# Softmax divided before the transpose, and values as the weights of the mix, in the block stage of a fused kernel

**Profiler page.** The page is one execution under the profiler, slowest core; times in us unless marked ns, Lnnn a source line. Parts: engine busy times, 40 slices in busy tenths (PEclk is TensorE's granted clock), DMA queues, the critical chain, the costliest instruction groups (busy, mean ns, idle before and its releaser), DMA issues. The chain is left out here.

```text
span 7747.5 us, 210128 instructions
## 1 busy us (share of the span) xinstructions
PE 6272.7 (81%) x89686; PEld 4765.5 (62%) x89701; DVE 4981.2 (64%) x18070; ACT 2827.6 (36%) x4815; POOL 833.2 (11%) x804
## 2 busy tenths in 40 slices
PE   4454569899888798988979968888888888888887
PEld 3343457677666588888867645556565556555655
DVE  6777954554548766666654467576586675775864
ACT  1221223333323411111111135555456455554553
POOL 1113500000000200000000021111110110111101
PEclk7666879999999855555579989998999999999989
DMA  1000000000000000000000000000000000000000
GB/s 33 1 0 3 1 29 1 1 1 1 1 5 1 5 4 4 4 4 4 4 23 1 6 14 2 7 6 2 10 2 2 11 2 7 6 2 10 2 2 14
DMA packets 61311, 45.99 MB, mean 6 GB/s; under 512 B 22521, under 2 KB 56125, under 8 KB 60227
## 3 DMA queue, kind: packets, MB, share of 16 engines
q1 hardware_dynamic: 60355, 32.26, 1.6%
HBM read 30.14 MB, written 2.10 MB: 4 GB/s over the span
## 5 line engine op out<-in xcount | busy, mean ns | idle before, releaser
L357 DVE TENSOR_REDUCE peak<-ps 128x8 f32<-128x1024 f32 (+1 forms) x832 | 816.6, 1023 | 261.0 <-PE ps L279 260.4
L399 ACT ACTIVATE e<-ps,H_lowT_c 77x1024 f32<-77x1024 f32 x384 | 405.6, 1105 | 261.2 <-PE ps L303 261.2
L399 ACT ACTIVATE e<-ps,H_lowT_s 128x1024 f32<-128x1024 f32 x384 | 407.0, 1111 | 249.3 <-PE ps L303 249.3
L317 PEld LDWEIGHTS ps<-e,H_vt 128*32 128x32 f32 (+1 forms) x12288 | 320.9, 112 | 256.4 <-ACT e L399 141.7
L317 PE MATMUL ps<-e,H_vt 128*32 128x128 f32 (+1 forms) x12288 | 434.5, 282 | 23.6 <-DVE xs L377 17.7
L303 PE MATMUL ps<-H_qr,H_km 32*128 32x128 f32 (+1 forms) x12288 | 426.6, 278 | 0.0
L303 PEld LDWEIGHTS ps<-H_qr,H_km 32*128 32x128 f32 (+1 forms) x12288 | 412.1, 171 | 15.5 <-issue 2.4
L2418 POOL TENSOR_TENSOR H_rstd<-H_veps,neghalf 128x4 f32<-128x4 f32 (+1 forms) x146 | 160.8, 1101 | 2120.8 <-DVE H_veps L2414 2120.8
L1950 PE MATMUL ps<-F_hp,F_encW 128*128 128x1 bf16 (+2 forms) x12288 | 363.5, 166 | 25.6 <-issue 22.4
L2112 ACT ACTIVATE F_ex<-ps,F_nm 16x77 f32<-16x77 f32 x256 | 81.3, 317 | 817.8 <-DVE F_nm L2018 817.8
L407 ACT ACTIVATE oT<-ps 128x512 f32<-128x512 f32 x416 | 248.4, 597 | 354.1 <-PE ps L317 354.1
(11 more groups left out here) (633 smaller groups left out, 14026.3 us busy)
## 6 DMA issues: line engine op xcount, KB each, us to landing
G_w<-in_L_ffn_w SPq DMA_DIRECT2D x16, 256.0 KB
H_f<-in_L_xcond_f_w SPq DMA_DIRECT2D x12, 256.0 KB
H_nw<-in_L_xcond_n_w SPq DMA_DIRECT2D x21, 128.0 KB, 2.1
A_cond<-in_cond SPq DMA_DIRECT2D x1, 2048.0 KB
out_x<-x_all SPq DMA_DIRECT2D x1, 2048.0 KB, 8.7
ctx_rows<-in_ctx SPq DMA_DIRECT2D x1, 1232.0 KB
D_wq<-in_L_xcond_attn_wq SPq DMA_DIRECT2D x2, 512.0 KB
D_wk<-in_L_xcond_attn_wk SPq DMA_DIRECT2D x2, 512.0 KB
```

The source lines that it names most:

```text
L317: last = nc.tensor.matmul(ps[PAD_COLS * s:PAD_COLS * (s + 1), FLAT, r * S:(r + 1) * S], vt_of(u)[0:keys, QUAD * r + s, :], e[0:keys, half, ...
L357: last = nc.vector.tensor_reduce(peak[:, HL * half:HL * (half + 1)], view, AX.X, ALU.max, negate=True)
L399: nc.scalar.activation(e[0:keys, half, :], ps[0:keys, AGAIN[half]:AGAIN[half] + 2, :].rearrange("p b t -> p (b t)"), ACT.Exp, bias=low(u) ...
```

**Timings so far.**

| what | value |
| --- | --- |
| time, median of 3 runs | 7761.64 us (7757.42 to 7773.49) |
| the profiled execution | 7749.24 us, span 7747.5 us |
| TensorE busy over the span | 6272.7 us (81%) |
| VectorE busy | 4981.2 us (64%) |
| ScalarE busy | 2827.6 us (36%) |
| GpSimd busy | 833.2 us (11%) |
| the block stage's phases | about 1040 to 2290 us of the span |

**Reference program.**

```python
def mha(xq, ctx, wq, wk, wv, wo, bo):            # D = 128, H = 16, DH = 64, INNER = 1024
    q = (xq @ wq).reshape(b, sq, H, DH).transpose(0, 2, 1, 3)
    k = (ctx @ wk).reshape(b, sk, H, DH).transpose(0, 2, 1, 3)
    v = (ctx @ wv).reshape(b, sk, H, DH).transpose(0, 2, 1, 3)
    scores = jnp.einsum('bhqd,bhkd->bhqk', q, k) / math.sqrt(DH)
    attn = jax.nn.softmax(scores, axis=-1)
    out = jnp.einsum('bhqk,bhkd->bhqd', attn, v)
    return out.transpose(0, 2, 1, 3).reshape(b, sq, INNER) @ wo + bo
...
h1 = adaln(x, t, norm1_w, norm1_b)
x = mha(h1, h1, attn1_wq, attn1_wk, attn1_wv, attn1_wo, attn1_bo) + x
h2 = adaln(x, t, norm2_w, norm2_b)
x = mha(h2, context, attn2_wq, attn2_wk, attn2_wv, attn2_wo, attn2_bo) + x
h3 = adaln(x, t, norm3_w, norm3_b)
x = glu_ff(h3, ff_w1, ff_b1, ff_w2, ff_b2) + x
```

**Patch.**

- VectorE sums each unit's exponentials and inverts the sums; GpSimd multiplies the exponentials by them, ahead of the transpose.
- The mix has the values as weights and the transposed shares as moving data, two heads to the two halves of the partitions. Its outputs have channels on partitions, ScalarE copies them to a tile of their own, and the transposes of the outputs are gone, as is the column of ones.
- The exponentials have three buffers in place of two, and scores run three units ahead.
- The values go to PSUM banks 4 to 7, behind the first scores, and ScalarE alone copies them. Where an attention phase follows an attention phase, its queries and keys are made before the last two mixes of the phase ahead.
- The next phase's layer norm and its transposes move into the loop over units.

```diff
+                e_third = sb("D_e_third", [128, HL * S], scope=st)
+                share = sb("D_share", [128, 3, HL], scope=st)
...
+                weights = lambda N: (e[:, 0, :], e[:, 1, :], e_third[:])[N % 3]
+                ADD_AT, NORMAL_AT, TURN_AT = 1, 2, 3
...
# TensorE, the new mix
+                            def mix(n):
+                                N, u, half = N0 + n, n // 2, n % 2
+                                pe.wait_ge(sem["pT_ready"], 2 * N + 2)
+                                if N >= 2:
+                                    pe.wait_ge(sem["out_read"], N - 1)
+                                for c in range(4):
+                                    for x in range(2):
+                                        last = nc.tensor.matmul(ps[W * x:W * (x + 1), OUT + n % 2, c * S:(c + 1) * S],
+                                                                vv[0:keys, u, HL * half + 2 * c + x, :], pT[0:keys, n % 2, 4 * x + c, :],
+                                                                start=True, stop=True, skip_group_check=True)
+                                last.then_inc(sem["pv_done"], 1)
# TensorE, the new order of a phase
+                            if not ahead(s):
+                                queries(s)
+                                keys_out(s)
+                            jobs_read(pe, first_job(s) + 16)
+                            scores(0)
+                            scores(1)
                             if s > 0:
                                 pe.wait_ge(sem["mix_added"], s)
...
+                            values_out(s)
+                            scores(2)
+                            pe.wait_ge(sem["v_read"], 8 * (m + 1))
+                            for n in range(NU):
+                                turn(n)
+                                if n + 3 < NU:
+                                    scores(n + 3)
+                                if n == NU - 2 and ahead(s + 1):
+                                    pe.wait_ge(sem["shifted"], N0 + NU)
+                                    queries(s + 1)
+                                if n == NU - 1 and ahead(s + 1):
+                                    keys_out(s + 1)
+                                if n == TURN_AT + 1:
+                                    pe.wait_ge(sem["xnT_ready"], s + 2)
+                                mix(n)
+                                if n == TURN_AT:
+                                    pe.wait_ge(sem["out_read"], N0 + n)
+                                    turn_rows(pe, s + 1, bank=turned_in(s + 1))
+                            pe.wait_ge(sem["out_read"], N0 + NU)
                             lay_bias(per(OUT), for_each(wa[a, "bo"][:]))
...
-                            pe.wait_ge(sem["o_normed"], NU * (m + 1))
-                            for c in range(2 * U):
-                                bank = job_bank(pe, k0 + 24 + c)
-                                for i in range(4):
-                                    last = nc.tensor.transpose(ps[:, bank, i * S:(i + 1) * S],
-                                                               o_all[:, c // 2, ((c % 2) * 4 + i) * D:((c % 2) * 4 + i + 1) * D], ident[:])
-                                last.then_inc(sem["proj_done"], 1)
...
# ScalarE, the loop over units
+                            for n in range(NU):
+                                if n == TURN_AT + 1:
+                                    modulate(s + 1)
+                                take_turned(n)
+                                if n:
+                                    take_out(n - 1)
+                                if n + 3 < NU:
+                                    exponential(n + 3)
...
# VectorE
+                            def sums(n):
+                                N = N0 + n
+                                dve.wait_ge(sem["exp_done"], N + 1)
+                                step(nc.vector.tensor_reduce(share[:, N % 3, :], by_head(weights(N)), AX.X, ALU.add))
+                                nc.vector.reciprocal(share[:, N % 3, :], share[:, N % 3, :]).then_inc(sem["sums_ready"], 1)
...
+                            shift(0)
+                            shift(1)
+                            for n in range(NU):
+                                sums(n)
+                                if n + 2 < NU:
+                                    shift(n + 2)
...
# GpSimd
+                            for n in range(NU):
+                                at = weights(N0 + n)[:, 0:HL * keys].rearrange("p (h k) -> p h k", h=HL)
+                                pool.wait_ge(sem["sums_ready"], N0 + n + 1)
+                                nc.gpsimd.tensor_tensor(at, at, share[:, (N0 + n) % 3, :].unsqueeze(2).broadcast_to([128, HL, keys]),
+                                                        ALU.mult).then_inc(sem["weights_ready"], 1)
```

More of the change, by code:

```diff
@@ L146, in turn_rows @@
             last.then_inc(sem["zT_done"], 1)
[L152 to L243, removed]
@@ L1253, in stage_block @@
                 LAST = len(phases) - 1
-                first_job = lambda s: sum(8 if a == 3 else 32 for _, a in phases[:s])
+                first_job = lambda s: sum(8 if a == 3 else 16 for _, a in phases[:s])
                 attention = lambda s: sum(a < 3 for _, a in phases[:s])
                 rows = lambda g: res[:, g * U:(g + 1) * U, :]
+                keys_of = lambda s: S if phases[s][1] == 1 else CL
+                ahead = lambda s: 0 < s <= LAST and phases[s][1] < 3 and phases[s - 1][1] < 3
+                turned_in = lambda s: TURN if s == 0 or phases[s - 1][1] == 3 else OUT
+                weights = lambda N: (e[:, 0, :], e[:, 1, :], e_third[:])[N % 3]
+                ADD_AT, NORMAL_AT, TURN_AT = 1, 2, 3
                 with nc.Block() as block:
@@ L1259, in _, with queries @@
                     def _(pe):
[L1260 to L1268, removed]
+                        def queries(s):
+                            k0 = first_job(s)
+                            pe.wait_ge(sem["xnT_ready"], s + 1)
@@ L1273, in attend, with keys_out, values_out @@
+                        def keys_out(s):
+                            k0 = first_job(s)
                             for c in range(NB):
                                 bank = job_bank(pe, k0 + NB + c)
-                                nc.tensor.matmul(ps[:, bank, 0:U * keys], wa[a, "wk"][:, c * D:(c + 1) * D], src,
+                                nc.tensor.matmul(ps[:, bank, 0:U * keys_of(s)], wa[phases[s][1], "wk"][:, c * D:(c + 1) * D], rows_in(s),
                                                  start=True, stop=True).then_inc(sem["proj_done"], 1)
-                            turn_next(s)
+                        def values_out(s):
+                            a, keys, m = phases[s][1], keys_of(s), attention(s)
@@ L1278, in attend @@
                             for c in range(2 * U):
-                                bank = job_bank(pe, k0 + 2 * NB + c)
-                                nc.tensor.matmul(ps[0:keys, bank, :], src[:, (c // 2) * keys:(c // 2 + 1) * keys],
+                                if c >= 4:
+                                    pe.wait_ge(sem["v_read"], 8 * m + c - 3)
+                                nc.tensor.matmul(ps[0:keys, 4 + c % 4, :], rows_in(s)[:, (c // 2) * keys:(c // 2 + 1) * keys],
                                                  wa[a, "wv"][:, (c % 2) * 512:(c % 2 + 1) * 512],
-                                                 start=True, stop=True).then_inc(sem["proj_done"], 1)
@@ L1283, in attend, with scores, turn @@
-                            jobs_read(pe, k0 + 24)
-                            pe.wait_ge(sem["xnT_ready"], s + 2)
+                                                 start=True, stop=True).then_inc(sem["v_done"], 1)
+                        def attend(s):
+                            (g, a), m, keys = phases[s], attention(s), keys_of(s)
+                            N0 = NU * m
+                            def scores(n):
+                                u, half = n // 2, n % 2
+                                if n >= 2:
+                                    pe.wait_ge(sem["shifted"], N0 + n - 1)
+                                for i in range(HL):
+                                    h = HL * half + i
+                                    at = slice(W * (h % 2), W * (h % 2 + 1))
+                                    last = nc.tensor.matmul(ps[:, SCORE + 2 * half + i % 2, (i // 2) * S:(i // 2) * S + keys],
+                                                            qT[at, h // 2, u * S:(u + 1) * S], kT[at, h // 2, u * keys:(u + 1) * keys],
+                                                            start=True, stop=True)
+                                last.then_inc(sem["scores_done"], 1)
+                            def turn(n):
+                                N = N0 + n
+                                pe.wait_ge(sem["weights_ready"], N + 1)
+                                if N >= 1:
```

(140 more changed lines are left out.)

36 lines of the change are left out of this document (12 added, 24 removed).

**After the run.** The edit saved 1.8% of the run time.

The changed kernel takes 7617.61 us (median of 4 runs, 7611.13 to 7630.72) against 7759.53 us (7750.33 to 7773.49) for the kernel before, measured beside it. The ratio is 0.9823, 95% interval 0.981 to 0.9836: 142 us less. The profiled execution went from 7749.24 to 7611.13 us.

What follows compares the result with a forecast made beforehand. TensorE was taken to bound the stage: 185 us less work, less 49 us given back as idle time, is 136 us, so 7761.6 becomes about 7625 us, with 7570 to 7700 in 8 cases of 10.

Steps and rivals of the forecast that it cites:

- The output transposes: Block stage: the transposes of the finished outputs are removed from TensorE, 59.4 us less work.
- The mix: Attention mix on TensorE: 64-channel weights writing alternate partition halves overlap, so 275.7 us falls to about 150, 125 us less.
- TensorE's work, 185 us predicted: Block stage: shorter mix and missing output transposes together take 185 us of work off TensorE.
- The waits given back: Block stage: TensorE idle time that grows, 29 us from VectorE's pace and 20 us at phase starts and ends.
- VectorE's third pass over each unit: Units of 128 keys: VectorE's pace of 3.85 us against about 3.4 of TensorE work gives back some 29 us.
- a longer start and end of each phase: Each phase: GpSimd's multiply lengthens start and end, where queries also wait for the last shift; 20 us taken.
- The multiply of 128 x 1024: GpSimd's multiply of the exponentials: about 2.5 us for 1024 columns, under VectorE's pace.
- Queries and keys ahead, and three in flight: Attention phases: three units in flight and queries and keys ahead keep TensorE supplied otherwise; no size given.
- The strongest way to the other side: 128-key units: GpSimd and VectorE slow each other, 6.5 us a unit, about 170 us more, ending near 7795; slower 0.07.

**Why the prediction was right, and where two of its terms were not.**

The measured 7617.6 us lie 7 us from the predicted 7625. The main cause is the one named: the stage is bound by TensorE, and TensorE's busy time there fell by 142 us (1143.71 to 1001.86) while its idle time rose by 9. The stage got 133 us shorter. But the sum was 185 us of work less 49 us of waits, and the measured terms are 142 and 9. Two misses of some 40 us each nearly cancel: that the total came within 7 us is luck, the direction and its cause are not.

**The output transposes: right.** The prediction took their 59.4 us of TensorE work off the path. They are gone, and with them the waits around them: from the last mix of a phase to its output product it was 5.6 us and is 0.7 us, which over 16 phases is 79 us. The trace shows this; no run put the transposes back alone.

**The mix: right in size at full clock, short of it in the kernel.** The prediction wanted 125 us from 64-column weights whose neighbours write different halves of the partitions. The mix of a unit (one sequence and 8 heads) went from 2.05 to 1.09 us at full clock, which over 128 units is 123 us. In the kernel its busy time fell from 275.7 to 161.5 us, 114 us. With the matmuls in an order in which neighbours share a half it took 1.58 us. So half of the step comes from the overlap and half from the narrower weights; the prediction gave it all to the overlap. The Trainium skill's page "TensorE: Matmul & The Clock Gate" says in its section on LDWEIGHTS that a weight load takes time by its columns, and in Part 3 that tiles in different column groups work at once; the 2.05, 1.58 and 1.09 us agree with both. With the overlap alone undone the kernel loses 43 us, give or take 20.

**The step that was mis-sized: TensorE's work, 185 us predicted, 142 measured.** The prediction took every matmul at the rates of before, and the granted clock fell from 0.96 to 0.93 over the stage. Units of one cross phase of the changed kernel, TensorE in order of time:

```profile
1266.34 1.09 PE L1230 MATMUL ps<-pT,D_vv 77*64 77x128 f32 x16
...
1274.91 1.09 PE L1230 MATMUL ps<-pT,D_vv 77*64 77x128 f32 x16 [1.34 <-issue]
1275.93 1.48 PE L1218 MATMUL ps<-ident,D_e_third 128*77 128x128 f32 x8
1278.10 1.98 PE L1230 MATMUL ps<-pT,D_vv 77*64 77x128 f32 x16 [0.68 <-ACT pT L1339]
1280.01 1.99 PE L1218 MATMUL ps<-ident,e 128*77 128x128 f32 x8
```

After waits of 1.34 and 0.68 us, the same mix takes 1.98 us for 1.09: the lower of the two levels, 1.2 for 2.4 GHz. In this phase it is the late units, in which no scores are left to issue, that run so. With six small bf16 matmuls issued while TensorE waits at such places, the mix fell from 161.5 to 147.1 us, the transposes of the shares from 164.2 to 152.8, the queries from 122.7 to 115.2, and the kernel took 7595.1 us, 23 us less by the ratios, whose intervals just overlap. So the clock accounts for some 33 us of these three groups, most of the 43 us that were missing. In that run the stage's granted clock was 0.97, and without the bf16 matmuls' own 50.9 us TensorE was busy for 954.4 us, 189 us less than before the change. The prediction's 185 us of work were right at the clock of before; what it left out is that the clock would fall.

**The waits given back: 49 us predicted, 9 measured.** The 49 us were VectorE's third pass over each unit (29 us) and a longer start and end of each phase through GpSimd's multiply (20 us); waits that the change takes away were put at nothing. In the trace the waits ahead of the mix grew by 57.7 us (25.4 to 83.1), and 49.1 us of waits left elsewhere: 20.1 ahead of the transposes, 19.2 between a phase's last mix and its output product, 9.8 ahead of the scores. The transposes in the kernel before:

```profile
L174 PE MATMUL ps<-ident,e 128*77 128x128 f32 (+1 forms) x1024 | 150.3, 295 | 48.2 <-ACT e L231 48.1
```

So the size of the new waits was near, but not their place. TensorE now waits mostly for ScalarE's copy of the transposed shares. 28.2 us of it, once in each of the 16 phases, stand where ScalarE scales the next phase's layer norm, which the change moved into the loop, before it copies; ahead of the mix at 1274.91 above:

```profile
1272.37 1.49 ACT L1314 ACTIVATE D_nT<-ps,D_gb 128x128 f32<-128x128 f32 x4
...
1273.74 1.07 ACT L1339 ACTIVATE pT<-ps 77x512 f32<-77x512 f32 x2
```

No run moved that scaling. The sums and the multiply, to which the prediction gave most of the 49 us, are off the path for the most part: with both cut down to almost nothing the kernel took 7595.5 us, ratio 0.9813 with an interval of 0.9784 to 0.9842 that holds the changed kernel's 0.9823, and TensorE's idle time in the stage was 112.1 us for 131.6. At most some 30 us are in it. The multiply of 128 x 1024 was put at 2.5 us, from an add of two full operands, and took 1.90.

**Queries and keys ahead, and three in flight: named, but not priced.** The prediction only said that they keep TensorE supplied. With no queries or keys ahead the kernel loses 68 us, about half of the result; with that and the overlap in the mix both undone it loses 74, so the shorter mix pays almost nothing where no queries and keys are made ahead. In the traces of these two runs TensorE is busy equally long, since with both undone the granted clock was 0.96 against 0.90: the clock took back most of what the overlap saved. With two units in flight, each unit's scores issued behind the transposes of the unit two back, it took 8069.8 us, 456 us more. Less work and new order are thus not two causes whose shares add up: what the saved work is worth hangs on the order, through waits and through the clock.

**The strongest way to the other side did not happen.** It was that GpSimd and VectorE slow each other on the same tiles until the multiply takes 5 us. It took 1.90 us, and VectorE's passes over 128 x 1024 stayed at about 1.2 us.

What stays open: what makes the granted clock fall in one phase and not in its twin, and why it was higher with both steps undone than with one. A self-attention phase with 11.4 us of idle time kept it at 1.00, where a cross phase with 6.2 us had 0.84, and in the run with the overlap undone TensorE stood at half clock for about 48 us of a cross phase, for 28 of them busy throughout.

**What to carry to other kernels.**

When outputs are transposed only to become weights of the next product, turn the roles in the product before: with the values as weights the outputs come out turned, the weight load is half as wide, and two heads fill the two halves side by side. The division then has to go ahead of the product, which lengthens the chain of a unit; here one more unit in flight and an idle engine for the multiply hid most of it. Price the order together with the work: the overlap in the mix was worth 43 us with queries and keys ahead, and 7 us without, which is not clear of noise. And look at the granted clock after the change: here it fell from 0.96 to 0.93, and that took back most of the 43 us of work that were missing from the forecast.

**What the runs showed of the hardware.**

- A 128 x 1024 f32 multiply on GpSimd with one operand broadcast along the keys takes 1.90 us, while an add of two full 128 x 512 operands takes 1.28: less than twice for twice the columns.
- TensorE stayed at the lower clock while it was busy all the time. In the run with the overlap undone one cross phase was busy for 64.56 of 68.66 us at a mean granted clock of 0.65, and the cross phase just ahead of it, with the same kind of work, had 1.00. The third row is a part of the slow one, in which it was busy throughout:

```profile
1788.49:1846.94 58.45, 54.74 (x439) 41.23 (x439) 27.54 (x54) 27.45 (x52) 10.66 (x9) 1.00 0.00 1
1846.94:1915.60 68.66, 64.56 (x406) 53.79 (x407) 22.88 (x47) 25.85 (x45) 10.66 (x9) 0.65 0.00 1
1862.00:1890.00 28.00, 28.00 (x169) 24.89 (x170) 13.19 (x29) 10.82 (x20) 6.92 (x6) 0.51 0.00 1
```

- The granted clock of one kernel differs between executions, and the time with it: with the overlap undone they took from 7639.3 us at a mean clock of 0.841 over the span to 7688.3 us at 0.834.
